# Query norms of a recurrent attention kernel: transposed chunks squared and summed on ScalarE, with the stages in another order

### What is the reference?

```python
xn = layernorm(x)
qkv = silu(causal_dwconv4(xn @ qkv_w.T))            # q: 16 heads, k and v: 4 heads, repeated
q = q * rsqrt(sum(q * q, -1) + 1e-6) * 128 ** -0.5  # one norm per position and head
k = k * rsqrt(sum(k * k, -1) + 1e-6)
alpha, beta = exp(log_sigmoid(xn @ gk_w.T) / 16), sigmoid(xn @ b_w.T)
for t in range(512):                                # state S: [128, 128] per head
    S = S * alpha_t
    S = S + outer(k_t, (v_t - k_t @ S) * beta_t)
    o_t = q_t @ S
o = o * rsqrt(mean(o * o, -1) + 1e-5) * out_norm_w * silu(xn @ g_w.T)
s = o @ o_w.T
out = x + s * silu(ffn(xn))                         # ternary weights
```

### What does the change do?

TensorE no longer multiplies the squared query chunk by a column of ones. It transposes each head of the chunk into a bank of its own (positions on the partitions), and ScalarE squares each head from there, its sum output giving the norm in a column of the new tile qn. Each SQ stage now takes a bank of the rotation, where one bank held all four before. The query chunk may be overwritten by GpSimd once the transposes, not the squares, are done. The lists of stages are in another order on TensorE, ScalarE and VectorE.

```diff
--- before.py
+++ after.py
@@ -75,23 +75,23 @@
 
 ORDER = dict(
     pe="""
-        P0 Ra3 P1 Rb3 P2 TK Rc3 P3 Lc0 GR E0 Ld0 E1 E2 E3 TV Le0 P4 Lf0 Lc1 OT0 P5 Rb0 Ld1 Rd0 Rc0
-        Le1 OT1 OUT0 Ra1 QR1 OT2 Lf1 Rb1 OUT1 Rd1 Rc1 G0 OT3 OUT2 G1 QK0 G2 SQ0 SQ1 Ra2 QK1 SQ2 SQ3
-        QK2 OUT3 Rb2 QK3 QR2 Rc2 G3 Rd2 QR3""".split(),
+        Ra3 P0 P1 P2 Rb3 TK Rc3 P3 Lc0 GR Ld0 E0 E1 E2 E3 TV Le0 P4 Lf0 Lc1 OT0 Rb0 Ld1 Rd0 Rc0 P5
+        Le1 Ra1 OT1 OUT0 Rb1 OT2 OUT1 OT3 Rc1 QR1 G0 Rd1 G1 QK0 SQ0 Lf1 SQ1 QK1 OUT2 G2 Ra2 SQ2 SQ3
+        G3 Rb2 OUT3 QR2 Rc2 Rd2 QK2 QK3 QR3""".split(),
     act="""
-        P0 P1 H0 Rb3 TK H1 P2 Rc3 Ro3 Lc0 P3 E0 E1 E2 E3 TV Le0 FS0 Lf0 Lc1 H2 FS1 Rb0 P4 H3 Rc0 FS2
-        P5 Le1 Ro0 QR1 H4 Rb1 FS3 H5 G0 G1 Rc1 SQ0 SQ1 Lf1 G2 SQ2 Ro1 SQ3 Rb2 Rc2 Ro2 QR2 G3 QR3""".split(),
+        P0 P1 H0 Rb3 TK P2 Rc3 Ro3 H1 Lc0 P3 E0 E1 E2 Le0 E3 FS0 Lf0 Lc1 H2 Rb0 TV FS1 Rc0 P4 H3 FS2
+        P5 FS3 Rb1 H4 H5 Le1 QR1 G0 G1 Rc1 SQ0 Lf1 SQ1 Ro0 G2 SQ2 SQ3 Ro1 Rb2 G3 Rc2 QR2 Ro2 QR3""".split(),
     dve="""
-        Ra3 Ca0 Cb0 Cc0 Ca1 H0 Cb1 Cc1 SK Lt H1 Rs3 GT Ld0 FN BB0 BB1 BB2 BB3 Ca2 Cb2 Cc2 Ca3 Cb3 H2
-        Cc3 Ld1 OT0 H3 Ca4 Rd0 OT1 Cb4 Ra1 OUT0 Cc4 Ca5 Cb5 Cc5 H4 OT2 H5 OUT1 Rd1 OT3 G0 OUT2 Rs0
-        G1 QK0 G2 Ra2 SQ3 Rs1 QK1 QK2 QK3 OUT3 Rd2 Rs2 G3""".split(),
+        Ra3 Ca0 Cb0 Cc0 Ca1 H0 Cb1 Cc1 SK Lt Rs3 H1 GT Ld0 FN BB0 BB1 BB2 BB3 Ca2 Cb2 Cc2 Ca3 Cb3 H2
+        Cc3 Ld1 OT0 Rd0 H3 Ra1 OT1 Ca4 Cb4 OUT0 OT2 Cc4 OUT1 Ca5 Cb5 Cc5 OT3 H4 H5 G0 G1 QK0 Rd1 QK1
+        Rs0 OUT2 G2 Ra2 OUT3 Rs1 G3 Rd2 QK2 SQ3 QK3 Rs2""".split(),
     pool="""
         Rk0 SK FN Rk1 Rk2 IV0 IV1 IV2 QR1 QR2 QR3""".split())
 BACK = ("FN", "FS", "OT", "OUT")
 
 
 FREED = {"P": ("raw", 6), "GR0": ("gr", 1), "TV0": ("vn", 1), "TK0": ("kn", 1),
-         "E": ("e", 4), "OT": ("ot", 4), "OUT": ("acc", 4), "SQ0": ("nq", 1), "QK": ("pt", 4), "QR": ("eq", 3),
+         "E": ("e", 4), "OT": ("ot", 4), "OUT": ("acc", 4), "SQ": ("sq", 4), "QK": ("pt", 4), "QR": ("eq", 3),
          "G": ("gate", 4)}
 BANKS = 3
 
@@ -186,7 +186,7 @@
 
         KT, Kn, Vn = two("KT", SEQ), two("Kn", SEQ), two("Vn", SEQ)
         QT, SG, BP, PT = two("QT", 4 * SEQ), two("SG", 4 * SEQ), two("BP", 4 * SEQ), two("PT", 4 * SEQ)
-        rk, eq2, so = two("rk", NC), two("eq2", 16), two("so", 16)
+        rk, eq2, so, qn = two("rk", NC), two("eq2", 16), two("so", 16), two("qn", 16)
         wk, dec, rk2, ik = two("wk", 16), two("dec", 16), two("rk2", NC), two("ik", NC)
         ku, kq = sb("ku", [P, NC]), sb("kq", [P, NC])
 
@@ -460,13 +460,12 @@
                         mm.then_inc(C[done].sem, 1)
                     return go
 
-                def stats_q(n, p, c):
-                    wait(pe, C["sq"], n, 1 + c)
-                    if c == 0:
-                        wait_bank(pe, "SQ0", n)
+                def q_rows(n, p, c):
+                    wait(pe, C["silu"], n, 6)
+                    wait_bank(pe, f"SQ{c}", n)
                     for h in range(HG):
-                        mm = pe.matmul(bank("SQ0")[:, 4 * c + h:4 * c + h + 1], sqr[c % 2][:, h * P:(h + 1) * P],
-                                       cs[:, C_ONES:C_ONES + 1], start=True, stop=True)
+                        o = c * SEQ + h * P
+                        mm = pe.transpose(bank(f"SQ{c}")[:, h * P:(h + 1) * P], QT[p][:, o:o + P], ident)
                     mm.then_inc(C["sqp"].sem, 1)
 
                 def exponent(n, p, c):
@@ -620,7 +619,7 @@
                 bodies(pe, "pe", dict(
                     P=project, G=lambda n, p, t: project(n, p, t + 6), GR=gram,
                     TK=rows_of(KT, "silu", 1, "TK0", "tkp"), TV=rows_of(VT, "silu", 2, "TV0", "tvp"),
-                    SQ=stats_q, E=exponent, QR=row_g, QK=qk, OT=out_t, OUT=out_proj,
+                    SQ=q_rows, E=exponent, QR=row_g, QK=qk, OT=out_t, OUT=out_proj,
                     Lc=lc, Ld=ld, Le=le, Lf=lf, Ra=ra, Rb=rb, Rc=rc, Rd=rd),
                        before=dict(P0=scalars, P2=cumsums, TK=transpose_rows),
                        last=dict(OT0=lambda: first_ups(0, 1, 2), OT1=lambda: first_ups(3), OUT0=lambda: first_ups(4),
@@ -662,7 +661,7 @@
 
                 def k_rows(n, p, _):
                     wait(act, C["tkp"], n, 1)
-                    wait(act, C["sqp"], n - 1, 4)
+                    wait(act, C["nk"], n - 1, 1)
                     act.activation(sqr[1][:, :], bank("TK0")[:, :], ACT.Square).then_inc(C["sk"].sem, 1)
                     wait(act, C["kh"], n - 2, 3)
                     act.copy(Kn[p][:, :], bank("TK0")[:, :]).then_inc(C["kn"].sem, 1)
@@ -715,14 +714,13 @@
                     act.copy(OB[:, c * SEQ:(c + 1) * SEQ], bO[:, :]).then_inc(C["oe"].sem, 1)
 
                 def square_q(n, p, c):
-                    wait(act, C["silu"], n, 6)
-                    if c == 1:
-                        wait(act, C["nk"], n, 1)
-                    elif c == 0:
-                        wait(act, C["sqp"], n - 1, 3)
-                    else:
-                        wait(act, C["sqp"], n, c - 1)
-                    act.activation(sqr[c % 2][:, :], QT[p][:, c * SEQ:(c + 1) * SEQ], ACT.Square).then_inc(C["sq"].sem, 1)
+                    wait(act, C["sqp"], n, c + 1)
+                    wait(act, C["sq"], n, c)
+                    wait(act, C["nq"], n - 2, 1)
+                    for h in range(HG):
+                        last = act.activation(sqr[0][:, h * P:(h + 1) * P], bank(f"SQ{c}")[:, h * P:(h + 1) * P], ACT.Square,
+                                              accum_out=qn[p][:, 4 * c + h:4 * c + h + 1])
+                    last.then_inc(C["sq"].sem, 1)
 
                 def square_o(n, p, c):
                     wait(act, C["oe"], n, c + 1)
@@ -815,8 +813,8 @@
                     last.then_inc(C["gr"].sem, 1)
 
                 def stats_q(n, p, _):
-                    wait(dve, C["sqp"], n, 4)
-                    dve.tensor_scalar(eq2[p][:, :], bank("SQ0")[:, 0:16], OUT_EPS * P, OUT_EPS * P * 4e-6,
+                    wait(dve, C["sq"], n, 4)
+                    dve.tensor_scalar(eq2[p][:, :], qn[p][:, :], OUT_EPS * P, OUT_EPS * P * 4e-6,
                                       ALU.mult, ALU.add).then_inc(C["nq"].sem, 1)
 
                 def weigh(n, p, c):
@@ -1011,7 +1009,7 @@
                 def q_decay(n, p, c):
                     wait(pool, C["eq"], n, c)
                     wait(pool, C["qkp"], n, c + 1)
-                    wait(pool, C["sq"], n, c + 1)
+                    wait(pool, C["sqp"], n, c + 1)
                     q = QT[p][:, c * SEQ:(c + 1) * SEQ]
                     pool.tensor_tensor(q, q, gr[:, :], ALU.mult).then_inc(C["qt"].sem, 1)
```

### What does the profiler show before the change?

How to read it: one execution, slowest core, us unless ns; L and a number is a source line. 1 busy time by engine, 2 the same in 40 slices (tenths; PEclk the granted TensorE clock), 3 DMA queues, 4 the chain that set the end, 5 groups by cost and what they waited for, 6 DMA issues and landing times. The chain is left out here.

```text
span 1214.1 us, 21087 instructions
## 1 busy us (share of the span) xinstructions
PE 1124.1 (93%) x7010; PEld 800.6 (66%) x7010; DVE 815.0 (67%) x1622; ACT 610.1 (50%) x1253; POOL 652.5 (54%) x1279
## 2 busy tenths in 40 slices
PE   3765889999999999999999999999999999788998
PEld 2533657676767676767676767777776767675665
DVE  6554667686868685859595959585958686564433
ACT  1434556565656564747473737474747474422111
POOL 5064656465656656565657474838383838442400
PEclk9788999999999999999999999999999999989999
DMA  3121212222122222222222222121312120300111
GB/s 109 53 53 45 53 46 54 63 54 63 54 63 53 63 54 62 54 63 54 63 53 55 62 53 63 48 68 32 71 41 71 40 68 29 96 18 5 44 43 48
DMA packets 99094, 66.23 MB, mean 55 GB/s; under 512 B 76528, under 2 KB 84016, under 8 KB 98992
## 3 DMA queue, kind: packets, MB, share of 16 engines
q1 hardware_dynamic: 87643, 44.01, 13.8%
q10 hardware_dynamic: 11349, 20.93, 6.0%
HBM read 54.03 MB, written 10.88 MB: 53 GB/s over the span
## 5 line engine op out<-in xcount | busy, mean ns | idle before, releaser
L441 PE MATMUL bank<-xnT,wt 128*128 128x512 f32 x640 | 311.8, 611 | 16.9 <-ACT gr L688 12.3
L1030 POOL TENSOR_TENSOR blkt<-blkU,blkB 128x126 f32<-128x126 f32 (+22 forms) x496 | 209.5, 422 | 49.1 <-DMA blkB<-diag 11.5
L777 DVE SCALAR_TENSOR_TENSOR taps<-taps,cwt 128x511 f32<-128x511 f32 (+2 forms) x288 | 223.2, 788 | 8.7 <-ACT taps L637 4.2
L1033 POOL TENSOR_TENSOR blkU<-blkU,blkt 128x126 f32<-128x126 f32 (+22 forms) x496 | 199.8, 403 | 38.9
L441 PEld LDWEIGHTS bank<-xnT,wt 128*128 128x128 f32 x640 | 115.8, 195 | 124.7 <-issue 104.2
L504 PE MATMUL bank<-wot,OT 128*128 128x256 f32 x512 | 121.0, 379 | 0.2 <-DVE acc L912 0.2
L1066 POOL TENSOR_TENSOR Kh<-Kn,wk 128x512 f32<-128x512 f32 x48 | 52.2, 1088 | 109.2 <-PE bank L589 109.2
L504 PEld LDWEIGHTS bank<-wot,OT 128*128 128x128 f32 x512 | 93.7, 190 | 17.8 <-issue 7.6
L710 ACT ACTIVATE RY<-bank,rk 128x512 f32<-128x512 f32 x64 | 43.8, 684 | 118.1 <-PE bank L565 117.6
L1059 POOL TENSOR_TENSOR fo<-fx,nhalf 128x16 f32<-128x16 f32 x16 | 48.0, 2999 | 92.0 <-DVE fx L900 92.0
L659 ACT ACTIVATE th<-bank 128x512 f32<-128x512 f32 x64 | 38.2, 597 | 113.1 <-PE bank L441 113.1
(11 more groups left out here) (184 smaller groups left out, 2268.5 us busy)
## 6 DMA issues: line engine op xcount, KB each, us to landing
wt<-in_wa ACTq DMA_DIRECT2D x31, 512.0 KB, 3.6
wot<-in_wo SPq DMA_DIRECT2D x16, 512.0 KB, 3.6
blkB<-diag SPq DMA_DIRECT2D x16, 512.0 KB, 4.0
diag<-BP SPq DMA_DIRECT2D x64, 64.0 KB, 2.0
blkU<-in_cst SPq DMA_DIRECT2D x16, 256.0 KB, 2.7
tri_d<-blkU SPq DMA_DIRECT2D x16, 256.0 KB, 2.0
U<-tri_d SPq DMA_DIRECT2D x128, 32.0 KB, 2.8
wt<-in_wa ACTq DMA_DIRECT2D x15, 256.0 KB, 2.7
```

Source lines behind the costliest of these rows:

```text
L441: mm = pe.matmul(bank(name)[:, :], wt[:, t if t < 6 else t - 4, kk, :], xnT[:, kk, bass.ds((n // NG) * SEQ, SEQ)], start=(kk == 0), stop=( ...
L777: dve.scalar_tensor_tensor(a[:, d:SEQ], b[:, 0:SEQ - d], cwt[:, t, 3 - d:4 - d], a[:, d:SEQ], ALU.mult, ALU.add).then_inc(C["conv"].sem, 1)
L1030: pool.tensor_tensor(t, col, row, ALU.mult).then_inc(sub.sem, 1)
L1033: pool.tensor_tensor(u, u, t, ALU.subtract).then_inc(sub.sem, 1)
```

### How long did it take before?

| | before |
|---|---|
| time, median of 3 runs | 1221.09 us (1220.27 to 1224.02) |
| profiled execution, its own time | 1215.87 us |
| its span | 1214.1 us |
| mean granted TensorE clock | 0.983 |
| TensorE matmul busy | 1124.1 us (93%), 7010 instructions |
| TensorE weight load busy | 800.6 us (66%) |
| VectorE busy | 815.0 us (67%) |
| ScalarE busy | 610.1 us (50%) |
| GpSimd busy | 652.5 us (54%) |

### Faster or slower?

New time over old: 1.0048, so close to no change.

| | before | after |
|---|---|---|
| time, median | 1221.09 us (1220.27 to 1224.02, 5 runs) | 1226.93 us (1226.08 to 1229.14, 5 runs) |
| ratio after to before | | 1.0048, 95% interval 1.0033 to 1.0063 |
| profiled execution, its own time | 1215.87 us | 1229.14 us |
| its span | 1214.1 us | 1227.4 us |
| mean granted TensorE clock | 0.983 | 0.970 |

The kernel became 0.5% slower where 2% faster was forecast.

A forecast was written before the change was run, and what follows sets the result against it. TensorE was taken to bound the kernel, busy 138.3 of each 140 us. 1221.1 less 25 saved plus 2 for held banks gave 1198 us, range 1188 to 1210, faster with 0.91.

The forecast's parts named there:

- TensorE's saving: On TensorE, four one-instruction transposes replace eight column-sum instructions a chunk: 0.37 to 0.41 us a chunk saved, 24 to 26 us over 64.
- The squares and their banks: ScalarE's four squares hold one of three rotating banks about 1.6 us or more a chunk; 2 to 3 us off the gain.
- Nothing for the new order, which touches no large wait: Reordered stage lists were given no cost, as TensorE waits little as it is.
- The strongest case for slower: Sum outputs make squares about 700 ns, bursts hold banks, TensorE waits 2 us more a group, 32 in all: 1230; slower 0.05.
- ScalarE had idle time enough: On ScalarE, 4 us a group more for squares, perhaps 7 us for sum outputs; both fit its idle time.

The follow-up runs named there:

- E3: A ScalarE stage, the last chunk's decay exponential, not a run; the changed kernel with it moved back ahead of Le0 took 1205.78 us, ratio 0.9871.

### Why was the prediction wrong?

- **TensorE's saving: right.** The forecast took 0.37 to 0.41 us a chunk of norms off TensorE, 24 to 26 us in all. Two chunks went from 1.71 to 0.87 us, 0.42 a chunk. With one stage of ScalarE moved (see below) the usual item fell from 62.30 to 60.78 us, 1.52 us or 0.38 a chunk, and the kernel took 1205.8 us, inside the range that was stated.
- **The squares and their banks: the worry was misplaced.** The forecast set four squares at about 1.6 us a chunk from a 389 ns row and took 2 to 3 us off for banks held. A square takes 278 ns and its sum read 207, which overlap, and a chunk is through in 1.15 us. With one square in place of four (one sum for all four heads) it is 0.69 us, and the changed kernel took 1227.5 us against 1226.9, the version with the corrected order 1205.0 against 1205.8. So the length of the squares costs nothing that can be told in either.
- **"Nothing for the new order, which touches no large wait": this step failed, and it is the main cause.** In the new lists ScalarE makes the last chunk's decay exponential (E3) behind a stage of the triangular inverse (Le0) that waits 1.39 us for TensorE, so E3 ends 11.9 us into the item in place of 9.8. From it hangs a ring through VectorE, a DMA out and back, 30.4 us of block inverses on GpSimd and ScalarE's row decay, to the last TensorE stage of the item. That ring then sets the usual item at 62.03 us, and where the DMA returns latest (four of 13 items) it hands that on to TensorE too: the mean item of the middle has 62.45 us, against 62.30 before. TensorE waits 33.2 us in all before that last stage. Putting the one exponential back ahead of Le0 took that wait to 12.7 us, the mean item to 60.88 and the kernel from 1226.9 to 1205.8 us, 21 of the 29 us between forecast and result. ScalarE had idle time enough, as forecast; what counted was where in its list the stage stood.
- **Nearly half of the lengthening is a second effect that the late stage set off.** With E3 2.12 us later the last block on VectorE (BB3) ends 1.92 us later, 13.57 us into the item in place of 11.65. VectorE waits 1.00 us of this for E3; 0.85 us is that the second product of BB3 takes 1.26 us in place of 0.41, beside a product of GpSimd that had started 0.3 us ahead of it. It does so in 14 of 16 items, and in none with E3 back ahead of Le0. No run took this overlap alone away.
- **Why the kernel before did not show it by a wait.** The same swap made in the kernel before left it at 1220.6 us against 1219.6 (ratio 1.0014, interval 0.9998 to 1.0030). There the delay is taken up twice. VectorE is not through with the earlier blocks when E3 ends, so that BB3 ends only 0.61 us later for an E3 that ends 2.12 us later; and the inverses cannot start before a GpSimd product that waits for TensorE 19.9 us into the item, which covers the 0.61. At the ring's end the bank is free at 910.39 and next used at 911.28, by the projection that follows the last stage, 0.9 us to spare. In the change TensorE's own work in the item is 1.5 us shorter, and the new lists put the projection P5 behind the stage that this GpSimd product waits for, so that the product comes 1.4 us sooner; the inverses then waited 2.12 us for their blocks, and what they end later is no longer made up for by TensorE. A list of waits shows only what ends last now. How far the second path was from being waited for had to be read from the timelines of GpSimd and of the DMA queue, and the forecast drew on neither.
- **The strongest case for slower was the wrong mechanism.** It had the squares at 700 ns and their banks hold TensorE, 1230 us. The number came near by chance. That mechanism does exist with another order: with the old stage lists and the new norms the kernel took 1335.2 us, as a query-key product had to wait 2.92 us and the next 3.90 us for banks whose readers stood behind the squares. So a change of order was needed, and its one bad place cost what the change had earned.
- **What stays open.** Even with E3 put back the kernel stands 8 us above the forecast of 1198. In the profiled executions the stage TK (the transposes of the keys, once an item) of the second item comes at 113.7 us in place of 110.5 before, and from TK of the last item to the end it takes 239.4 us in place of 232.9 (granted clock between 1000 and 1120 us 0.89 in place of 0.97). So what is missing lies at the two ends of the pipeline. That other moves in the lists cause it is a guess: none was tried there, and one profiled execution of each kernel does not settle sizes of a few us.

### What carries over to other kernels?

When the engine that sets the time gets less work, ask which path was second: measure, from one fixed event of the loop, when each long chain on the other engines ends, and how far that is from the point where it would be waited for. In a software pipeline with fixed lists for each engine, a stage that starts a long chain is better not put behind one that waits for the busiest engine, even if its own engine is half idle: here that place cost 21 us. A chain with DMA in it needs some slack beyond its usual length, or the late transfers show in the time. A new order and a new operation are to be timed apart where that is possible, and where it isn't, moves of single stages are the test.

### What did the runs show of the hardware?

The sum output of an activation is a second instruction in the trace: 207 ns beside the 278 ns of a 128 x 128 square, overlapping, so that one head follows the next after 0.25 us (902.30, 902.57, 902.82, 903.07); on 512 columns it is 195 ns beside 597.

VectorE's product L836, 0.41 us as a rule (median 418 ns of 64), took 1.26 us when it started at 878.27 beside GpSimd's product Kh (877.96 to 879.26), and so in 14 of 16 items; with E3 ahead of Le0 the longest of the 64 is 0.44 us. With the swap in the kernel before, the same VectorE product started first (873.76, Kh at 873.93) and took 0.42 us, while Kh took 1.14 us in place of 1.04. The Trainium skill, GPSIMD Engine Reference, section Specifications, says that GpSimd shares its SBUF interfaces with VectorE and that there is contention with VectorE instructions that have two SBUF inputs. L836 has two, and the trace agrees with that, though no run took the overlap alone away.
